# Mixture of experts in a transformer block: tokens gathered by expert through lists in DRAM instead of every expert on every token

## The diff under test

Each token is computed only for its two chosen experts. While attention runs, a list in DRAM (`slots`, room for all 4096 tokens for each of 8 experts and a spare tile) is filled with empty records by one transfer of 1024 rows a turn. In the router each sequence's normalised tokens are turned to rows and copied twice into records of 130 words (the token, its gate and its row number). VectorE works out the top two in five groups of sequences and the slot of each choice, by prefix sums; 64 indirect transfers of GpSimd scatter the records into `slots`. The weights of all experts are split into high and low and stay in SBUF: W1 in the buffer of the normalised tokens, W2 in one of its own. VectorE makes a table with the expert and the first slot of each of 39 tiles of 256 tokens. In the tile loop SyncE reads both from the table and issues four transfers a tile, each with a wait ahead of it: W1 of its expert, SBUF to SBUF (512 KB), W2 (512 KB), the biases (66 KB) and the 256 records (130 KB). TensorE turns tile i, then makes the hidden rows of tile i-1 and the result of tile i-2. Two indirect transfers a tile scatter the answers to their rows in DRAM. When all are there, both answers of each token are read back, added, multiplied by the modulation and added to x.

Core of the diff (removed lines are shown only where a new part takes their place):

```diff
+CHOICES = 2
+TOKENS = B * S
+HALVES = 2
+TILE = HALVES * P
+EXPERT_TILES = (CHOICES * TOKENS + E * (TILE - 1)) // TILE
+RECORD = D + 2
+AT_WEIGHT, AT_ROW = D, D + 1
+SPARE = E * TOKENS
+SLOTS = SPARE + TILE
+FILL_ROWS = TOKENS * E // TURNS
+BIASES = D + FT
+PICKS = [(0, 2), (2, 4), (4, 6), (6, 7), (7, 8)]
...
-                gates=nc.dram_tensor("gate_rows", (E, B * S), F32, kind="Internal").ap())
+                slots=nc.dram_tensor("slots", (SLOTS, RECORD), F32, kind="Internal").ap(),
+                answers=nc.dram_tensor("answers", (CHOICES * TOKENS + TILE, D), F32, kind="Internal").ap())
...
+            def fill(i):
+                n = FILL_ROWS // TILE
+                rows = dram["slots"][bass.ds(i * FILL_ROWS, FILL_ROWS), :].rearrange("(n p j) c -> p n (j c)", p=P, j=HALVES)
+                sp.dma_start(rows, records.to_broadcast([P, n, HALVES * RECORD])).then_inc(filled, 16)
             double_keys(0, 0)
+            records = keep["empty"][:].rearrange("p j c -> p (j c)").unsqueeze(1)
+            sp.dma_start(dram["slots"][SPARE:SLOTS, :].rearrange("(p j) c -> p j c", j=HALVES), keep["empty"][:]).then_inc(filled, 16)
+            fill(0)
             def turn(i, b=None):
+                fill(i)
...
+        IN, W1S, OUT = 6, 3, 4
...
+            records = routing("records", [P, CHOICES, TILES, RECORD])
+        w1 = [sb(f"w1_in{i}", [P, 2, F], F32R) for i in range(W1S)]
+        t_relu = [sb(f"tile_relu{q}", [P, FT, TILE]) for q in range(2)]
+        r_hi, r_lo = ([sb(f"r_{v}{q}", [P, FT, TILE], F32R) for q in range(2)] for v in ("hi", "lo"))
+        h_hi, h_lo = ([sb(f"h_{v}{q}", [P, TILE], F32R) for q in range(2)] for v in ("hi", "lo"))
+        picked_up = [sb(f"tile_in{i}", [P, HALVES, RECORD]) for i in range(IN)]
+        bias_in = [sb(f"bias_in{i}", [P, BIASES]) for i in range(IN)]
+        answer = [sb(f"answer{q}", [P, HALVES, D]) for q in range(OUT)]
+        low_part = [sb(f"low_part{q}", [P, HALVES, D]) for q in range(2)]
+        w2_here = [sb(f"w2_in{i}", [P, FT, 2, D], F32R) for i in range(W1S)]
...
-            for e in range(1, E):
-                if e >= 2:
-                    load_weights(e)
-                for half in range(2):
-                    load_gates(e, half)
+            sp.wait_ge(bias_loaded, 16)
+            sp.wait_ge(b1_copied, 1)
+            sp.wait_ge(w1_lo, E)
+            sp.wait_ge(table_ready, 2)
+            for i in range(N):
+                e = sp.value_load(table[0:1, 0, i:i + 1], min_val=0, max_val=E - 1)
+                base = sp.value_load(table[0:1, 1, i:i + 1], min_val=0, max_val=SPARE)
+                wait(sp, t_hidden, (i - W1S + 1) * FT)
+                sp.dma_start(f32(w1[i % W1S][:]), f32(hT[:, bass.ds(e, 1), :, :].rearrange("p a v n -> p (a v) n"))).then_inc(w1_in[i % W1S], 16)
+                if i == 0:
+                    sp.wait_ge(scattered, CHOICES * TILES * 16)
+                wait(sp, t_y, (i - W1S + 1) * HALVES)
+                sp.dma_start(f32(w2_here[i % W1S][:].rearrange("p f v n -> p (f v n)")),
+                             f32(w2[:, bass.ds(e, 1), :, :, :].rearrange("p a f v n -> p (a f v n)"))).then_inc(w2_in[i % W1S], 16)
+                if i >= IN:
+                    sp.wait_ge(answered[(i - IN) % OUT], ((i - IN) // OUT + 1) * HALVES * 16)
+                sp.dma_start(bias_in[i % IN][:], biases[:, bass.ds(e, 1), :].rearrange("p a n -> p (a n)")).then_inc(tile_in[i % IN], 16)
+                sp.dma_start(picked_up[i % IN][:].rearrange("p j c -> p (j c)"),
+                             dram["slots"][bass.ds(base, TILE), :].rearrange("(p j) c -> p (j c)", j=HALVES)).then_inc(tile_in[i % IN], 16)
+            for q in range(OUT):
+                sp.wait_ge(answered[q], len(range(q, N, OUT)) * HALVES * 16)
+            for b in range(B):
+                for k in range(CHOICES):
+                    at = k * TOKENS + b * S
+                    to = acc[:, b, :] if k == 0 else f32(hT[:, b, 0, :])
+                    sp.dma_start(to, dram["answers"][at:at + S, :].rearrange("(p t) d -> p (t d)", t=NT)).then_inc(back[b], 16)
+            for b in range(B):
+                sp.wait_ge(added, B + b + 1)
+                sp.dma_start(dram["out"][:, tiles_of(b), :], x[:, tiles_of(b), :]).then_inc(stored, 16)
             sp.wait_ge(stored, B * 16)
...
-                    nc.gpsimd.tensor_tensor(seq(acc, b), seq(acc, b), gated_y[q][:], ALU.add).then_inc(y_added, 1)
+            def split_w2(e):
+                pool.wait_ge(w2_loaded[e % 2], (e // 2 + 1) * 16)
+                raw = w2_raw[e % 2][:].rearrange("p (k d) -> p k d", k=FT)
+                nc.gpsimd.tensor_copy(w2[:, e, :, 0, :], raw).then_inc(w2_hi, 1)
+                pool.wait_ge(w2_hi, e + 1)
+                nc.gpsimd.tensor_tensor(w2[:, e, :, 1, :], raw, f32(w2[:, e, :, 0, :]), ALU.subtract).then_inc(w2_lo, 1)
+            def scatter(b, t, k):
+                g = [hi > b for lo, hi in PICKS].index(True)
+                pool.wait_ge(slots_ready, g + 1)
+                pool.wait_ge(rows_copied, CHOICES * (b + 1))
+                tile = b * NT + t
+                nc.gpsimd.indirect_dma_start(out=dram["slots"], out_offset=bass.IndirectOffsetOnAxis(ap=slot[:, k, tile:tile + 1], axis=0),
+                                             in_=records[:, k, tile, :], in_offset=None).then_inc(scattered, 16)
...
+            todo = [(b, t, k) for b in range(B) for t in range(NT) for k in range(CHOICES)]
             for b in range(LAG, B):
                 ln_rstd(nc, pool, keep, ln, b, tiles_of(b))
+                if b == LAG:
+                    for k in range(CHOICES):
+                        nc.gpsimd.iota(records[:, k, :, AT_ROW:AT_ROW + 1].bitcast(I32), pattern=[[S, B], [1, NT]],
+                                       base=k * TOKENS, channel_multiplier=NT)
+                    nc.gpsimd.tensor_copy(biases[:, :, D:BIASES], keep["b1"][:]).then_inc(b1_copied, 1)
+                for e in range(2 * (b - LAG), min(E, 2 * (b - LAG) + 2)):
+                    split_w2(e)
+                if b == B - 2:
+                    for item in todo[:4]:
+                        scatter(*item)
+            for item in todo[4:]:
+                scatter(*item)
+            for i in range(1, N + 3):
+                m = i - 1
+                if m < N:
+                    for half in range(2):
+                        at = slice(half * 2, half * 2 + 2)
+                        pool.wait_ge(t_rectified, m * FT + 2 * half + 2)
+                        wait(pool, t_y, (m - 1) * HALVES)
+                        nc.gpsimd.tensor_copy(r_hi[m % 2][:, at, :], t_relu[m % 2][:, at, :]).then_inc(t_rhi, 1)
+                m = i - 3
+                if 0 <= m < N:
+                    if m:
+                        pool.wait_ge(answered[(m - 1) % OUT], ((m - 1) // OUT + 1) * HALVES * 16)
+                    for j in range(HALVES):
+                        pool.wait_ge(t_answer, m * HALVES + j + 1)
+                        row = picked_up[m % IN][:, j, AT_ROW:AT_ROW + 1].bitcast(U32)
+                        nc.gpsimd.indirect_dma_start(out=dram["answers"], out_offset=bass.IndirectOffsetOnAxis(ap=row, axis=0),
+                                                     in_=answer[m % OUT][:, j, :], in_offset=None).then_inc(answered[m % OUT], 16)
+            for b in range(B):
+                pool.wait_ge(back[b], CHOICES * 16)
+                nc.gpsimd.tensor_tensor(acc[:, b, :], acc[:, b, :], f32(hT[:, b, 0, :]), ALU.add).then_inc(both, 1)
...
+            def split_w1_hi(e):
+                act.wait_ge(w1_loaded[e % 2], (e // 2 + 1) * 16)
+                act.wait_ge(hidden, (e + 1) * FT)
+                nc.scalar.activation(hT[:, e, 0, :], w1_raw[e % 2][:], ACT.Copy).then_inc(w1_hi, 1)
+            def copy_rows(b):
+                act.wait_ge(rows_turned, b + 1)
+                for k in range(CHOICES):
+                    nc.scalar.activation(records[:, k, tiles_of(b), 0:D], ps_turn[1][:].rearrange("p (t d) -> p t d", t=NT),
+                                         ACT.Copy).then_inc(rows_copied, 1)
...
+            for i in range(N + 3):
+                if i < N:
+                    act.wait_ge(t_turned, i + 1)
+                    wait(act, t_hidden, (i - 1) * FT)
+                    nc.scalar.activation(h_hi[i % 2][:], ps_turn[i % 2][:, 0:TILE], ACT.Copy).then_inc(t_hi, 1)
+                m = i - 3
+                if 0 <= m < N:
+                    for j in range(HALVES):
+                        act.wait_ge(t_y, m * HALVES + HALVES)
+                        wait(act, t_biased, (m - 2) * HALVES + j + 1)
+                        nc.scalar.activation(low_part[m % 2][:, j, :], ps_y[m % 2][:, j * TILE + D:(j + 1) * TILE], ACT.Copy,
+                                             scale=picked_up[m % IN][:, j, AT_WEIGHT:AT_WEIGHT + 1]).then_inc(t_low, 1)
+                m = i - 1
+                if 0 <= m < N:
                     for f in range(FT):
```

(187 more changed lines are left out.)

331 lines of the change are left out of this document (150 added, 181 removed).

## The computation

```python
mod = (_silu(c) @ wmod).reshape(8, 6, 1, -1)          # sa, ca, ga, sb, cb, gb
h = _layernorm(x) * (1 + ca) + sa
x = x + ga * attention(h, W_K, W_Q, W_V, W_O)         # causal, 16 heads
h = _layernorm(x) * (1 + cb) + sb
x = x + gb * ffn(h)

def ffn(inputs, rw1, rb1, rw2, rb2, W1, b1, W2, b2):
    xf = inputs.reshape(T, D)                         # T = 4096 tokens
    score = relu(xf @ rw1 + rb1) @ rw2 + rb2
    _, topi = top_k(score, 2)
    gate = softmax(where(mask_of(topi), score, -inf))
    out = 0
    for e in range(8):
        h = relu(xf @ W1[e] + b1[e])
        y = h @ W2[e] + b2[e]
        out = out + gate[:, e:e + 1] * y              # gate is 0 for 6 of 8 experts
    return out
```

## Where the time went without the edit

| | before |
|---|---|
| time, median of 3 runs | 1235.66 us (1235.61 to 1235.84) |
| profiled execution, its own time | 1235.69 us |
| span of its profile | 1233.9 us, 26833 instructions |
| TensorE (PE) busy | 1190.5 us, 96% |
| VectorE (DVE) busy | 1087.0 us, 88% |
| ScalarE (ACT) busy | 874.7 us, 71% |
| GpSimd (POOL) busy | 426.8 us, 35% |
| granted TensorE clock, mean | 0.987 of full speed |
| DMA | 99.79 MB, 81 GB/s on the mean |

### Its profile

One profiled execution on the slowest core, in us unless ns is written; L12 is line 12 of the kernel. 1 busy time (PEld: TensorE's weight loads), 2 busy tenths in 40 slices (PEclk: granted clock), 3 DMA queues, 4 the chain that ended last, 5 costly groups with the idle time before them and its releaser, 6 DMA issues. The chain is left out here.

```text
span 1233.9 us, 26833 instructions
## 1 busy us (share of the span) xinstructions
PE 1190.5 (96%) x6957; PEld 1034.1 (84%) x6957; DVE 1087.0 (88%) x2494; ACT 874.7 (71%) x1996; POOL 426.8 (35%) x635
## 2 busy tenths in 40 slices
PE   4599999999999999999999999899999999999997
PEld 4489999999999999999999999754788888888886
DVE  6788898898898889889889889865889999999997
ACT  2488888888888888888888888665554544555453
POOL 4243444344344443443443344310002323232322
PEclk9599999999999999999999999999999999999999
DMA  7243333333333333333333333110320210220102
GB/s 159 69 103 90 98 102 93 95 101 94 98 98 94 102 94 94 105 90 98 105 86 102 104 83 94 27 35 1 135 74 35 86 68 17 86 86 3 65 10 60
DMA packets 63902, 99.79 MB, mean 81 GB/s; under 512 B 14312, under 2 KB 25584, under 8 KB 61808
## 3 DMA queue, kind: packets, MB, share of 16 engines
q1 hardware_dynamic: 60608, 97.33, 28.5%
q10 hardware_dynamic: 3264, 2.10, 0.6%
HBM read 25.86 MB, written 2.23 MB: 23 GB/s over the span
## 5 line engine op out<-in xcount | busy, mean ns | idle before, releaser
L563 POOL TENSOR_SCALAR probs<-probs,inv_sum 128x512 f32<-128x512 f32 (+3 forms) x512 | 266.3, 533 | 428.1 <-DVE inv_sum L674 428.1
L1003 ACT ACTIVATE relu<-ps_h,b_sb 128x512 f32<-128x512 f32 x256 | 171.6, 688 | 167.2 <-PE ps_h L75 164.5
L631 ACT ACTIVATE probs<-probs,neg_max 128x512 f32<-128x512 f32 (+3 forms) x512 | 285.4, 568 | 5.3 <-DVE neg_max L689 3.7
L670 DVE TENSOR_TENSOR pt_lo<-ps_probsT,pt_hi 128x896 fp32r<-128x896 f32 (+1 forms) x256 | 207.8, 823 | 63.4 <-ACT pt_hi L610 60.1
L689 DVE CUSTOM_DVE_ANT_0 probs<-ps_scores,mask 128x512 f32<-128x512 f32 (+3 forms) x512 | 238.2, 484 | 13.4 <-PE ps_scores L763 6.2
L610 ACT ACTIVATE pt_hi<-ps_probsT 128x896 fp32r<-128x896 f32 (+1 forms) x256 | 166.6, 703 | 105.8 <-PE ps_probsT L785 105.8
L1112 DVE TENSOR_TENSOR r_lo<-relu,r_hi 128x1024 fp32r<-128x1024 f32 x128 | 197.7, 1545 | 4.4
L949 POOL TENSOR_TENSOR acc<-acc,gated_y 128x512 f32 (+1 forms) x56 | 91.4, 1632 | 293.3 <-DVE gated_y L1081 293.3
L73 PE MATMUL ps_out<-pt_hi,v_hi 128*128 128x256 f32 (+2 forms) x512 | 166.4, 325 | 2.3 <-DVE pt_lo L670 2.1
L74 PE MATMUL ps_out<-pt_lo,v_hi 128*128 128x256 f32 (+2 forms) x512 | 166.1, 324 | 0.0
L75 PE MATMUL ps_out<-pt_hi,v_lo 128*128 128x256 f32 (+2 forms) x512 | 165.8, 324 | 0.0
(11 more groups left out here) (146 smaller groups left out, 2459.2 us busy)
## 6 DMA issues: line engine op xcount, KB each, us to landing
k_twice<-k_hi SPq DMA_DIRECT2D x256, 128.0 KB, 2.3
w_in<-aw SPq DMA_DIRECT2D x64, 256.0 KB, 2.3
k_pad<-k_lo SPq DMA_DIRECT2D x128, 128.0 KB, 2.4
gate_all<-gate_rows SPq DMA_DIRECT2D x16, 1024.0 KB, 4.7
h_in<-hT SPq DMA_DIRECT2D x8, 512.0 KB, 3.0
w_raw<-in_L_ffn_W SPq DMA_DIRECT2D x16, 256.0 KB, 3.1
out_x<-x_rows SPq DMA_DIRECT2D x8, 256.0 KB, 2.3
wq_sb<-in_L_attn_W_Q ACTq DMA_DIRECT2D x1, 512.0 KB, 4.2
```

Of the source, the lines that this page charges most:

```text
L563: nc.gpsimd.tensor_scalar(probs[u][:, at], probs[u][:, at], inv_sum[:, u, k:k + 1], 1.0, ALU.mult, ALU.mult).then_inc(normed, 1)
L631: nc.scalar.activation(probs[u][:, s_cols(qt)], probs[u][:, s_cols(qt)], ACT.Exp, bias=neg_max[:, u, k:k + 1], scale=-1.0, accum_out=row_s ...
L670: nc.vector.tensor_tensor(pt_lo[:, a:b], ps_pt[:, a:b], f32(pt_hi[:, a:b]), ALU.subtract).then_inc(pt_lo_done, 1)
L1003: nc.scalar.activation(relu[q][:, f, :], ps_h[f][:], ACT.Relu, bias=keep["b1"][:, e, f:f + 1]).then_inc(rectified2, 1)
```

## Measured

Change in run time: +10.8%.

| | before | after |
|---|---|---|
| time, median | 1235.75 us (1235.61 to 1235.89, 4 runs) | 1369.3 us (1368.92 to 1369.72, 4 runs) |
| span of the profile | 1233.9 us | 1367.3 us |
| TensorE busy, share of the span | 96% | 79% |
| granted TensorE clock, mean | 0.987 | 0.861 |
| DMA | 99.79 MB | 163.02 MB |

The kernel became slower: the ratio is 1.1081, with a 95% interval of 1.1062 to 1.11.

A forecast was written before the change was run, and what follows sets the result against it. It took TensorE's stretch plus a round trip, 9.3 us a tile, to bound the loop: 1236 - 352 + 363 + 69 = 1316 us. It predicted 1310 us, slower, range 1215 to 1415, with chance 0.79 of slower by over 0.2%.

The forecast's parts named there:

- The change removes 352 us, and 20 us of old tail and overlap: Expert stage: its 64 steps of 24 matmuls, about 352 us, go; 20 us of old tail and overlap also come off.
- a round trip of 4.3 us: Tile loop: three SyncE issues behind the wait for tile i-3's result, then landing behind 512 KB, add 4.3 us an iteration.
- TensorE's stretch is 5.0 us: Tile loop: seven small ScalarE and VectorE operations, 2.8 us, then 1.9 us of matmuls make TensorE's stretch 5.0 us.
- Half clock would add 2.2 us an iteration: Tile loop: a half-idle TensorE held at half clock would add about 2.2 us an iteration, 85 us, the high end.
- 50 us from the end of the router to the first W2: Between router and tile loop: 64 late scatters at about 1.2 us each leave 50 us before the first W2.
- 12 us more in the router: Router: estimated to take 12 us more than before.
- 5 us for the fills in attention: Attention: the fills were estimated to add 5 us.
- 22 us of tail: Behind the tile loop: the new tail was estimated at 22 us.
- The way to the other side: Tile loop: round trip hides, only bytes count, near 6 us a tile, kernel about 1190 us; faster by over 0.2% had 0.19.
- the ring: Tile loop: last result matmul, SyncE's issues, landing of records, TensorE's work, then again; forecast at 9.3 us a tile.

## Looking back

### Why the forecast of slower was right, and why the time came out above it

The main cause of the measured loss is the order in which SyncE waits and issues. The transfer of a tile's records, which TensorE needs first in an iteration, stood behind a wait for the last matmul of the iteration before. From the fourth of the 39 tiles on, each iteration was therefore a round trip: TensorE idle for 4.16 us until the records landed, then its work. With only the issues of biases and records moved ahead of both copies of weights and their waits, the same work and the same bytes took 1185.4 us for 1369.3, an iteration 5.13 us for 9.92. That is faster than the 1236 us of the kernel before, so it is the order, and not lists, copies or scatters as such, that turned a gain of 51 us into a loss of 134.

Half clock is part of that cost. With TensorE idle for over 4 us in each iteration its clock was granted at 0.50 (1.2 GHz) for about 4.7 of its 5.8 us of work. With 30 matmuls whose result nobody reads put into each wait, and the order as it was, the granted clock was 0.98 in the loop, the work 3.6 us and the kernel took 1298.9 us: 70 us came back with the clock. The Trainium skill, "TensorE: Matmul & The Clock Gate", section "HAM oscillation — how this bites in real kernels", describes this shape, bursts of matmuls shorter than the wait for a transfer between them, where every burst starts at half clock again. The trace agrees in kind: the work at full clock, 3.6 us, is shorter than the wait of 4.16, and the granted clock was 0.50 in the first 4.7 us of work and 0.93 in the last 0.9.

Point by point, with the steps of the forecast in short:

- "The change removes 352 us, and 20 us of old tail and overlap." Right: 372 us were forecast, and 369 us of the old span lay behind the first expert matmul.
- "An iteration contains a round trip of 4.3 us, since the records are issued behind W2, behind the wait for the result." Right: 4.16 us of idle TensorE, ended by the records, and with the records first it fell to 1.3 us an iteration. It was found by asking, for each transfer of the in-order queue, when the waits ahead of it come true, and when it is needed.
- "TensorE's stretch is 5.0 us, since the result of tile i-2 waits for the answers of tile i-3." The number came near the measured 5.8 by luck; the reason was wrong. The count in that wait, (m - 1) x 2 for m = i-2, asks only for the answers up to tile i-4, and even those of tile i-3 are made (1108.1 us) before the result's first matmul starts (1108.5). At full clock the stretch was 3.6 us with the waits filled and 3.9 without the copy of W2, close to the 3.6 us that the forecast had for the matmuls and transposes alone. The term was 1.1 to 1.4 us too high. (Its two parts, 2.8 and 1.9 us, add up to 4.7; it is 5.0 only with two transposes.)
- "Half clock would add 2.2 us an iteration, the high end of the range." The size was right (5.8 us less 3.6 to 3.9 is 1.9 to 2.2), the place was wrong: it belonged in the likeliest case. TensorE's 3.6 us of work beside 4.3 us of waiting resembled the stretch from 35 to 40 us of the trace before, where TensorE was busy for 2.91 of 5 us and the granted clock was 0.50. The two errors together made an iteration 9.3 us instead of 9.92 and the loop 363 us instead of 391: 28 us of the 53 by which the forecast's sum of 1316 us was missed (the 1310 us that it named in the end are 6 us below its own sum). The rest is 16.5 us more before the loop, 10.7 more in the tail and 3 less of old time removed, less the 5 for the fills.
- "50 us from the end of the router to the first W2, with 12 us more in the router." 78.5 us to the first transpose of a tile instead of 62 (74.7 to the issue of the first W2, which waits for all scatters). The timeline of GpSimd in the changed kernel shows the first two scatters behind the last layer norm, and the last two:

```profile
861.43 1.09 POOL L1031 DMA_INDIRECT slots<-records,slot  x1 [0.20 <-issue]
862.83 0.99 POOL L1031 DMA_INDIRECT slots<-records,slot  x1 [0.30 <-issue]
...
935.96 0.96 POOL L1031 DMA_INDIRECT slots<-records,slot  x1 [0.30 <-issue]
937.22 0.95 POOL L1031 DMA_INDIRECT slots<-records,slot  x1 [0.30 <-issue]
```

  They follow each other every 1.26 us here (1.28 on the mean of the 60), which the forecast had at 1.2, and 60 of the 64 fill 861.4 to 938.2 us; only four had gone out earlier. The price of one was right, how few would be hidden behind the router was not. From 865 to 941 us TensorE was busy for 27 us only.
- "5 us for the fills in attention." They cost nothing: TensorE's first transposes behind attention start at 801.1 us before and at 799.8 us after, though 17 MB more were written in the meantime.
- "22 us of tail." 32.7 us from the last answer to the end. The last scatter has to land before the first answers are read back: SyncE issues that at 1341.5 us, 7 us after the last answer was made. A VectorE pass over a sequence took 1.74 us while GpSimd added the next ones (one row for five of them, to 1358.95) and 0.68 us behind that:

```profile
1350.76 8.19 POOL L1087 TENSOR_TENSOR acc<-acc,hT 128x512 f32<-128x512 f32 x5 [0.75 <-DMA hT<-answers]
...
1356.09 1.74 DVE L1323 TENSOR_TENSOR x_rows<-acc,x_rows 128x512 f32<-128x512 f32 x1
1357.75 1.74 DVE L1319 TENSOR_TENSOR acc<-acc,gate_b_rows 128x512 f32<-128x512 f32 x1
1359.42 0.68 DVE L1323 TENSOR_TENSOR x_rows<-acc,x_rows 128x512 f32<-128x512 f32 x1
```

- The way to the other side, "the round trip hides and only bytes count, about 1190 us", did not happen in the changed kernel. With biases and records issued first the kernel took 1185.4 us, but that agreement is luck in part: the iteration was 5.13 us and not near 6, which made up for the longer gap and tail, and bytes did not set it, since leaving out the 512 KB of W2 in each tile then gained only 15 us.

That the gap and the tail cost what they do is read from the traces; no run took them away alone. What limits the loop once biases and records go first was read from the traces as well, and not tested. The records of the next tile still stand behind W2's wait for the last result matmul, so the ring spans two iterations (10.0 us for two) and TensorE waits 1.3 us an iteration. Without the copy of W2 as well an iteration is 4.67 us, and GpSimd, busy for 64.8 of 100 us, waits 28.0 for its own scatters to land. TensorE's own work at full clock is 3.6 to 3.9 us.

### What to carry to other kernels

In a queue that issues in order, write down for each transfer which waits stand ahead of it and in which iteration it is needed: a wait for the end of iteration i-1 ahead of a transfer that iteration i starts with is a full round trip each time, however many buffers there are (six for the records here). Put the transfer needed first in front, and order the others by when their buffers come free; then look at what stands ahead of the same transfer of the next iteration, since a wait left there makes a longer ring, as here. When a sum has TensorE wait in each iteration, work it out at half clock as well, and give that case real weight: with a wait of 4.16 us most of the work was granted 0.50 here, with one of 3.1 us it was granted 1.00. A change that removes nearly two thirds of the matmul columns (39 x 28 x 256 for 64 x 24 x 512) still has to be priced by its serial ends: the stretch of the 64 scatters and the tail with the read-back took 111 us here (78.5 and 32.7), in which TensorE had little to do.

### What the runs showed of the hardware that was not expected

- The busy share of the profile did not tell the clock: with waits of 4.16 us TensorE was 58% busy and its clock 0.66 on the mean, with waits of 3.1 us it was 54% busy and its clock 1.00. Busy time itself grows at half clock, though: the first figure is made of 292 matmuls in 100 us, the second of 433.
- Thirty matmuls whose result nobody reads, in each wait, made the kernel 70 us faster (1298.9 for 1369.3 us).
- Writing 520 KB of list a turn during attention, between the transfers of keys and weights, moved nothing: attention took no longer with the DMA share at 0.42 than before with 0.35 (both from 40 to 801 us).
- GpSimd was held about 0.96 us by an indirect transfer of 128 rows and issued one every 1.26 us.
- While GpSimd added one sequence after another in the tail, six VectorE passes beside it took 1.74 to 1.77 us each instead of 0.68. That the two engines hinder each other is the obvious reading; no run separated them.
